# Two orders of work in a multi-level convolution: x chunks behind the relu rows, attention ahead of the border

**Profile.** How to read it: one execution, slowest core, us unless ns; L and a number is a source line. 1 busy time by engine, 2 the same in 40 slices (tenths; PEclk the granted TensorE clock), 3 DMA queues, 4 the chain that set the end, 5 groups by cost and what they waited for, 6 DMA issues and landing times. The chain is left out here.

```text
span 2852.4 us, 37558 instructions
## 1 busy us (share of the span) xinstructions
PE 2475.2 (87%) x11638; PEld 1991.5 (70%) x11638; DVE 2142.0 (75%) x2823; ACT 1100.1 (39%) x1757; POOL 894.2 (31%) x824
## 2 busy tenths in 40 slices
PE   3878888789996999999995777777938999999998
PEld 3666766568885888888884666666726777777776
DVE  5545555644446988888887788888768999999998
ACT  1322222211004998989984222222113332332332
POOL 6655445132203444444446744444101000000000
PEclk9988999878887999999997888898958999999999
DMA  7333332200006777777772043333441333333332
GB/s 140 85 92 92 81 77 66 51 20 13 13 8 139 219 221 216 209 223 219 218 200 101 17 149 141 141 144 137 162 188 64 120 96 93 115 104 94 105 114 60
DMA packets 345087, 338.82 MB, mean 119 GB/s; under 512 B 57648, under 2 KB 308400, under 8 KB 331696
## 3 DMA queue, kind: packets, MB, share of 16 engines
q1 hardware_dynamic: 337056, 335.53, 40.5%
q10 hardware_dynamic: 7952, 2.30, 0.5%
HBM read 211.60 MB, written 122.62 MB: 117 GB/s over the span
## 5 line engine op out<-in xcount | busy, mean ns | idle before, releaser
L169 PE MATMUL ps_all<-vh,u_h 128*128 128x512 f32 x960 | 385.6, 402 | 29.9 <-DVE vl L2923 29.8
L171 PE MATMUL ps_all<-vh,u_l 128*128 128x512 f32 x960 | 383.3, 399 | 0.0
L170 PE MATMUL ps_all<-vl,u_h 128*128 128x512 f32 x960 | 382.9, 399 | 0.0
L2832 ACT ACTIVATE vh<-rt,gn 128x528 fp32r<-128x528 f32 x192 | 130.4, 727 | 448.2 <-DVE rt L2900 322.1
L169 PE MATMUL ps_all<-vh,t_h 128*128 128x512 f32 x576 | 231.5, 402 | 23.2 <-DVE vl L1976 22.7
L169 PEld LDWEIGHTS ps_all<-vh,u_h 128*128 128x128 f32 x960 | 180.8, 188 | 85.2 <-issue 39.1
L170 PE MATMUL ps_all<-vl,t_h 128*128 128x512 f32 x576 | 230.1, 400 | 0.0
L171 PE MATMUL ps_all<-vh,t_l 128*128 128x512 f32 x576 | 229.3, 398 | 0.0
L1815 POOL TENSOR_TENSOR zr<-zr,z 128x256 f32<-128x256 f32 x128 | 122.6, 978 | 338.6 <-DMA xr<-in_x 338.6
L171 PEld LDWEIGHTS ps_all<-vh,u_l 128*128 128x128 f32 x960 | 181.0, 189 | 46.2
L170 PEld LDWEIGHTS ps_all<-vl,u_h 128*128 128x128 f32 x960 | 181.2, 189 | 45.4
(11 more groups left out here) (404 smaller groups left out, 6651.2 us busy)
## 6 DMA issues: line engine op xcount, KB each, us to landing
xr<-in_x SPq DMA_DIRECT2D x128, 256.0 KB, 3.6
x_layer<-xr SPq DMA_DIRECT2D x64, 512.0 KB, 2.6
xq<-x_layer SPq DMA_DIRECT2D x32, 1024.0 KB, 4.9
x_layer<-xq SPq DMA_DIRECT2D x32, 1024.0 KB, 3.8
out<-ot SPq DMA_DIRECT2D x64, 512.0 KB, 5.2
xw<-in_x SPq DMA_DIRECT2D x112, 288.0 KB, 4.4
xc<-in_x SPq DMA_DIRECT2D x120, 256.0 KB, 3.9
xw<-x_layer SPq DMA_DIRECT2D x16, 1152.0 KB, 8.7
```

Of the source, the lines that this page charges most:

```text
L169: pe.matmul(o, wh, xh, start=first, stop=False, skip_group_check=True)
L170: pe.matmul(o, wh, xl, start=False, stop=False, skip_group_check=True)
L171: return pe.matmul(o, wl, xh, start=False, stop=last, skip_group_check=True)
L2832: act.activation(vh[:, v % 2, n, :, :].rearrange("p a b -> p (a b)"), rt[:, n, :, :].rearrange("p a b -> p (a b)"), ACT.Identity, scale=gn ...
```

**Timings so far.**

- time, median of 3 runs: 2853.21 us (2853.14 to 2855.95)
- profiled execution: its own time, its span: 2854.23 us, 2852.4 us
- PE (TensorE matmul) busy: 2475.2 us, 87%
- DVE (VectorE) busy: 2142.0 us, 75%
- ACT (ScalarE) busy: 1100.1 us, 39%
- POOL (GpSimd) busy: 894.2 us, 31%
- granted TensorE clock, mean: 0.917 of full speed

**Reference program.**

```python
def _conv_att2(x, ...):                       # attention block of one level
    f_att, f_idt = x[:, :16], x[:, 16:]
    pooled = f_att.mean(axis=(2, 3))
    ker = (gelu(pooled @ kg_w1.T + kg_b1) @ kg_w2.T + kg_b2).reshape(b, 16, 1, 3, 3)
    out = conv13x13(f_att, lk_filter) + depthwise3x3(f_att, ker)
    return conv1x1(concat([out, f_idt]), fus_w, fus_b)

def _msdam(x, ...):
    for i in range(4):                        # level 0: full size; level i: mean over 2^i x 2^i
        y = x if i == 0 else block_mean(x, 2 ** i)
        y = relu(conv3x3(y, ds_w3[i], ds_b3[i], dilation=(1, 5, 7, 9)[i]))
        feats.append(conv1x1(y, ds_w1[i], ds_b1[i]))
    out = att(feats[0]) + sum(upsample(att(feats[i])) for i in (1, 2, 3))
    return conv1x1(out, fin_w, fin_b)

# x: (8, 64, 128, 128), float32; _gn: group norm in 32 groups
x = x + _msdam(_gn(x), ...)                   # layer 0
x = x + shifted_sum(conv3x3(_gn(x)), conv5x5(_gn(x)))   # layer 1
```

**Change tried.** Level 1: `prep_at` keeps chunks 2, 3 and 4 at the first three relu rows; chunks 5 to 7 follow the last relu row on GpSimd, and on VectorE the low parts of the features, together with the aggregation of the statistics. The matmul of the group mean moves from before the filter's second tile to before its sixth. Attention stage of level 0: ScalarE copies the kept row and columns of image s to new buffers at the start of the period, `border(s)` reads the copies, `add_attention(a, 0)` waits for the copies of the image before and stands ahead of `outputs(i, 0)`.

```diff
             def prep_at(k):
-                return [(2,), (3,), (4, 5), (6,), (7,)][k]
+                return [(2,), (3,), (4,), (), ()][k]
...
                     # GpSimd, level 1, body
                             if nxt:
                                 for c in prep_at(k):
                                     prep_chunk(i + 1, c)
+                        if nxt:
+                            for c in range(5, NX):
+                                prep_chunk(i + 1, c)
...
                     # VectorE, level 1, body
                         chain_pooled_dve(dve, i, ((1, 1),), pooled_s, chain, ps_ch)
-                        if nxt:
-                            stats_begin(i + 1)
                         for hf in range(2):
...
                             ins.then_inc(f_l, 1)
+                        if nxt:
+                            for c in range(5, NX):
+                                prep_chunk(i + 1, c)
+                            stats_begin(i + 1)
                         chain_taps_dve(dve, i, 1, chain, ker_s, ps_ch)
...
                     # TensorE, level 1, body
-                            between[1] = lambda: group_mean_pe(pe, stats, i + 1, avg)
+                            between[5] = lambda: group_mean_pe(pe, stats, i + 1, avg)
                             between[14] = lambda: group_var_pe(pe, stats, i + 1, avg)
...
             colr = sb("colr", [P, 2, NPAIR], stack=st)
+            rows = sb("rows", [P, W], stack=st)
+            cols = sb("cols", [P, 2, NPAIR], stack=st)
...
                     # ScalarE, attention stage
+                    def snapshot(s):
+                        act.wait_ge(x_keep, 2 * (s + 1))
+                        act.wait_ge(x_kept, 4 * (s + 1))
+                        act.wait_ge(e_st, 16 + 16 * s)
+                        act.activation(rows[:, :], rowr[:, :], ACT.Identity).then_inc(x_snap, 1)
+                        act.activation(cols[:, :, :], colr[:, :, :], ACT.Identity).then_inc(x_snap, 1)
+
                     def period(i, a, s, n):
                         first = i is None
                         if i is not None:
                             high(i, 8, isinstance(i, int) and i == 0)
+                        if s is not None:
+                            snapshot(s)
...
                     # VectorE, attention stage, add_attention
+                        if c == 0 and not (isinstance(a, int) and a == 0):
+                            dve.wait_ge(x_snap, 2 * a)
                         if c in (0, 3):
...
                     # border
-                        dve.wait_ge(x_keep, 2 * (s + 1))
-                        dve.wait_ge(x_kept, 4 * (s + 1))
-                        stats.done(dve.tensor_scalar(colf[:, :, 1:1 + NPAIR], colr[:, :, :], ms[:, 0:1], ms[:, 1:2],
+                        dve.wait_ge(x_snap, 2 * (s + 1))
+                        stats.done(dve.tensor_scalar(colf[:, :, 1:1 + NPAIR], cols[:, :, :], ms[:, 0:1], ms[:, 1:2],
                                                      ALU.subtract, ALU.mult))
...
-                            ins = dve.tensor_scalar(rowf[hp, 2:2 + W], rowr[hp, :], ms[hp, 0:1], ms[hp, 1:2],
+                            ins = dve.tensor_scalar(rowf[hp, 2:2 + W], rows[hp, :], ms[hp, 0:1], ms[hp, 1:2],
                                                     ALU.subtract, ALU.mult)
...
                     # period
                         if s is not None:
                             spread(s)
+                        if a is not None:
+                            add_attention(a, 0)
                         if i is not None:
                             outputs(i, 0)
...
                         if s is not None:
                             border(s)
                         if a is not None:
-                            add_attention(a, 0)
                             add_attention(a, 1)
                             low_lk(a, 3)
```

More of the change, by code:

```diff
@@ L2160, in conv_kernel @@
             xq_f = [sl("xq_f0"), sl("xq_f1")]
-            x_keep, x_kept, x_st = sl("x_keep"), sl("x_kept"), sl("x_st")
+            x_keep, x_kept, x_st, x_snap = sl("x_keep"), sl("x_kept"), sl("x_st"), sl("x_snap")
             stats = Steps(sl("stats"), GSTEPS + 2)
```

**Estimate beforehand.** TensorE was taken as the engine with the work, waiting for VectorE in both places. Level 1's 45 us and the attention stage's 43 us sum to 88 us; a little off for contention gives 2770 us, range 2735 to 2815.

**After the run.** The kernel now needs 2.5% less time.

The changed kernel took 2780.9 us (median of four runs, 2775.67 to 2783.34) against 2853.18 us before on the same chip: a ratio of 0.9747, 95% interval 0.9725 to 0.9768, which is 72.3 us less.

| stretch | before, us | after, us | difference |
|---|---|---|---|
| start to the filter result of image 0 | 121.6 | 129.6 | +8.0 |
| level 1, images 1 to 6 | 375.6 | 339.1 | -36.5 |
| level 1, image 7 | 60.0 | 62.6 | +2.7 |
| from there to the last aggregation (levels 2 and 3, convs of level 0, attention) | 1557.4 | 1508.5 | -48.9 |
| layer 1 | 737.8 | 737.0 | -0.8 |

What follows compares the result with a forecast made beforehand.

Steps and rivals of the forecast that it cites:

- Level 1: Weight sums' wait for VectorE's relu-sum reduction falls from 8.9 to about 1.5 us, 1 us returns: 45 us over seven images.
- the attention stage: TensorE's 13.2 us waits for the first addition: moving it ahead cuts a period from 69.3 to about 62 us, 43 us.
- taken off for contention: Over the whole kernel: a little subtracted from the 88 us sum for contention that moves with the order.
- The rival that was named: VectorE's delayed chain stops TensorE in filter and components, some 3 us more per image and period: about 2885 us; slower 0.07.
- image 0: Level 1's first image, put down as a gain of 6.4 us like the other images.
- the border: Attention stage: TensorE's border matmuls, after the fifth component, wait about 6 us because VectorE's border work ends 6.9 us later.
- ScalarE's two copies: Attention stage: ScalarE's two small copies are hidden, with no time put for them.

**Why the prediction was right in its direction and where its steps missed.**

The forecast was 2770 us (2735 to 2815), and 2780.9 us was measured. The main cause of the measured gain is the order of VectorE's work in front of what TensorE waits for, in two places that act on their own: with the level 1 part alone the kernel took 2824.24 us, 29.5 us less than before, and with the attention part alone 2807.28 us, 46.5 us less; together 2780.9 us, 72.3 us less. That the total came so near the forecast is in part luck. Level 1 gave 19 us less than was put for it and the attention stage 6 us more, and 5 us had been taken off for contention, which in fact added to the gain. The rival that was named, a kernel near 2885 us because VectorE's delayed work would stop TensorE for longer than the old waits, did not come: the waits that came back were shorter than those that went. (Its sum was also off: 3 us in each of seven images and six periods are 39 us, not the 32 us that lead to 2885.)

**Level 1: the cause was named in half, image 0 was counted wrong, and the last image became slower.** The forecast took 45 us from this step: TensorE's wait of 8.9 us per image for the reduction of the relu sums would fall to 1.5 us and 1 us would come back, 6.4 us for each of seven images. For images 1 to 6 this is nearly what happened: 6.1 us each. The wait fell to 1.0 us, and waits of 1.2 us for the statistics and about 1.1 us for GpSimd's low parts came back. A part of the rest is TensorE's clock. Before, the half of the features behind the 9.3 us wait ran with 0.21 us from one 256-column matmul to the next at a granted clock of 0.50, the 1.2 GHz level, and after the change with 0.115 us at 1.00, the 2.4 GHz level; the granted clock of 260 to 320 us rose from 0.89 to 1.00.

Two things were missed. First, the step gave the wait to VectorE alone. With the chunks moved on VectorE and left on GpSimd, an image took 63.6 us instead of 62.6 us and the kernel 2875.17 us, slower than before: TensorE then waited 47.0 us in six images for GpSimd's low parts, which had come just as late as the reduction and could not be seen behind it. So the move on VectorE paid only together with that on GpSimd; GpSimd's move by itself was not tried. Second, image 0 was put down as a gain of 6.4 us and lost 8.0 us. In that image GpSimd also splits the large filter, and the split now stands behind chunk 7, whose load waits until VectorE has taken chunk 5 from the shared buffer, now behind the features; TensorE's wait for the split went from 2.3 to 16.1 us. With image 0 kept in the old order, its filter result came at 122.2 us instead of 129.6 us and the kernel took 2772.64 us. This term, 14.4 us off, is most of the 19 us by which the level fell short (45 us forecast, 25.8 us found in the trace). The last image, which takes no chunks at all, was 2.7 us slower: its waits are as before (7.4 us before, 7.6 us after), but the granted clock behind the longest of them was 0.82 for 15 us where it had been 1.00. It was slower by 1.3 to 2.3 us in the three other kernels with new chunk places too. But one kernel with the chunks at the old places (only GpSimd's differences of the attention stage cut) was also 1.1 us slower there, so the change is not shown to be the cause, and why the clock came back later was not tried.

**Attention: the size was right, the reason was half of it.** The forecast put the first addition of attention 18 us earlier, let outputs and border come 6.9 us later, and took a period from 69.3 to 62 us. Measured: from 69.6 to 62.3 us. TensorE's wait per period was 15.4 us; the forecast's 13.2 us is a mean over six waits, one of them of 2.3 us outside the full periods. It became three waits of 6.6 us together: 2.6 us for the border, where 6 us had been put, and 4.0 us for the outputs, where nothing had been put. A period did not gain the whole 8.8 us, since TensorE's busy time rose from 54.2 to 56.1 us: after the wait of 4.0 us that ends at 1850.6 us it ran at a granted clock of 0.50, the 1.2 GHz level, until about 1856.0 us, as it had for some 4 us after the long wait of before. The whole stage gave 49 us where 43 us had been put, as the shorter periods at both ends gained as well.

But the step counted waits only, and the sum had a little taken off for contention. It was the other way: less contention was a large part of the gain. Before, VectorE's sums for the dynamic weights ran beside GpSimd's two differences and took 3.19 us and, two of them, 4.01 us, for what takes 0.55 us each alone. The earlier addition moves them past the differences, and the addition with its statistics, which now runs beside GpSimd, is not slowed by it. That is why border and outputs came less late than forecast: from the end of the statistics' spread to the end of the border it is 20.1 us after the change and 18.0 us before, 2.1 us more, although 6.9 us of addition and 3.1 us of slowed copies lie in between. With GpSimd's two differences cut to one row of 70, which leaves the rest of them out, in both orders, the new order's lead shrank from 7.3 us to 3.1 us per period. So about 3 us are the order itself, which fills VectorE's waits, and about 4 us hang on the differences beside which VectorE's sums no longer run. The split is rough: each cut kernel ran once, and by VectorE's busy time, 59.8 us per period before and 57.0 us after, its instructions became 2.8 us shorter in all (5.7 us less for the sums, against slower copies and border).

The Trainium skill, in "SBUF — State Buffer", section "Who interferes with whom", says that VectorE and GpSimd share one pair of SBUF ports, held for a whole instruction; that a VectorE instruction with two SBUF inputs contends with a GpSimd instruction that reads SBUF; and that one with at most one SBUF input, outside the two-port modes, does not. This trace agrees: the sum of two SBUF operands went from 0.55 to 3.19 us, while the four additions of PSUM to x took 4.10 us beside GpSimd's low part and the start of its first difference against 3.96 us, and the statistics 2.47 us in both places. The copies of the kept row and columns have one SBUF input and were slowed all the same, to 2.28 and 1.22 us; whether they ran in a two-port mode no run here shows.

**What went as forecast without an experiment for it.** ScalarE's two copies cost nothing that shows; no wait on TensorE or VectorE in these periods names them.

**What to carry to other kernels.**

When a wait on the busiest engine names one producer, look at what the next waits would be if it were gone: here a second engine came equally late, and moving work on the first alone made the kernel slower. Follow moved work through the first and the last turn of the loop too, where one-time work stands behind it and a shared buffer ties one engine's order to another's load. And read VectorE's busy time by instruction beside GpSimd's timeline: an operation that is several times longer than its twin elsewhere is waiting, though it is counted as busy, and work with a PSUM source, or statistics, is what to put beside GpSimd's long operations.

**What the runs showed of the hardware that was not expected.**

In the changed kernel a VectorE copy of 64x128 elements took 2.28 us, from 1845.74 us to 0.08 us past the end of GpSimd's difference (2.20 us, also from 1845.74 us), against 0.20 us undisturbed; the wait is inside the instruction and nothing in the list of waits shows it. In the kernel before, after a wait of 15.3 us, TensorE ran at a granted clock of 0.50 to 0.52 for some 4 us more, so that the long waits of before cost more than their own length. The change did not win that part back in the attention stage: after a wait of only 4.0 us the granted clock was 0.50 for some 5 us of matmuls.
